# Layer 0's input: transposed in DRAM and normalised there by broadcast factors, in place of transposes on TensorE

### What is the reference?

```python
h = jnp.maximum(_layernorm(x, axis=-1), 0.0)
x = x + _L0_gnn_ref(h, adj, ...)      # layers 0 and 1
h = jnp.maximum(_layernorm(x, axis=-1), 0.0)
x = x + _L1_gnn_ref(h, adj, ...)      # layers 2 and 3

def _layernorm(x, axis=-1, eps=1e-05):
    m = jnp.mean(x, axis=axis, keepdims=True)
    v = jnp.var(x, axis=axis, keepdims=True)
    return (x - m) / jnp.sqrt(v + eps)

# layers 0 and 1, for each layer
u = jnp.einsum('bid,bjd->bij', h, h) / temper
delta = jax.nn.softmax(u, axis=-1) * adjacency_matrix
attn = delta / (jnp.sum(delta, axis=-1, keepdims=True) + 1e-10)
ctx = (attn * upper) @ (h @ wl.T + b_l) + diag * (h @ ws.T + b_s) + (attn * lower) @ (h @ wr.T + b_r)
h = relu(layernorm(ctx) * g + beta)
```

### Which lines change?

From the second pair on, x comes in transposed as a further input `x_t` (made on the host, as `adj_t` is), into a part of `wraw` that is free once the weights have been split. The factor and the offset of each node are written to DRAM and read back broadcast to all partitions, and GpSimd multiplies and adds them to the transposed x. ScalarE then writes `hThi` and the ReLU in place. The first pair still transposes, in borrowed PSUM banks. T of layer 0 stands earlier in the list for graph 0, the statistics of x move by half a layer, and the jobs of a turn fall from 202 to 196, which shifts the banks.

```diff
-        out += [("F", 0, l)] + [("H", 0, l)] + [("Z", 1, 0)] * (l == 0)
-        out += [("D", 0, l), ("T", 1, l), ("K", 0, l)]
+        out += [("F", 0, l)] + [("H", 0, l)]
+        out += [("D", 0, l)] + [("T", 1, l)] + [("T", 0, 0)] * none_left(l, last) + [("K", 0, l)]
...
-        out += [("F", 1, l)] + [("X", 0, 0), ("Z", 0, 0)] * (l == LAYERS - 1 and not last) + [("N", 0, 1)] * (l == 1)
+        out += [("F", 1, l)] + [("X", 0, 0)] * (l == LAYERS - 2 and not last) + [("X", 1, 0)] * none_left(l, last) + [("N", 0, 1)] * (l == 1)
...
-        out += [("T", 0, nxt)] * (not none_next) + [("K", 1, l)] + [("E", 0, nxt)] * (nxt in SOFT and not none_next) + ends[1]
-        out += [("X", 1, 0)] * none_left(l, last)
+        out += [("T", 0, nxt)] * (nxt > 0) + [("K", 1, l)] + [("E", 0, nxt)] * (nxt in SOFT and not none_next) + ends[1]
...
-BESIDE = {(1, 1): (0, 1), (0, 2): (1, 1), (1, LAYERS - 1): (0, 0)}
+BESIDE = {(1, 1): (0, 1), (0, 2): (1, 1), (1, LAYERS - 2): (0, 0), (1, LAYERS - 1): (1, 0)}
...
         if s == "T":
-            return [("T", b, l, c) for c in range(NC)]
+            return [("T", b, l, c) for c in range(NC) if l]
...
+        late = wraw[:, :, :, :].rearrange("p w c d -> p (w c d)")
+        xt = late[:, 0:NC * S].rearrange("p (c s) -> p c s", s=S)
+        x_rows = late[:, NC * S:(NC + 2) * S].rearrange("p (k s) -> p k s", s=S)
+        def by_rows(a):
+            return a.rearrange("p (t q) -> p t q", t=NT)
+        def of_rows(k):
+            return x_rows[:, k, :].rearrange("p (q t) -> p t q", t=NT)
...
# SyncE
+            def load_late(b, it):
+                if b == 0 and it == 0:
+                    for s in range(3):
+                        sp.wait_ge(w_split[s], LAYERS)
+                else:
+                    sp.wait_ge(htlo_done.sem, htlo_done.at(it, (1 - b, 0, NC - 1)))
+                sp.dma_start(xt, x_t[(it + 1) * 2 + b].rearrange("(c p) s -> p c s", p=P)).then_inc(xt_in.sem, 16)
+                sp.wait_ge(xoff_done.sem, xoff_done.at(it, (b, 0)))
+                sp.wait_ge(xroot_done.sem, xroot_done.at(it, (b, 0)))
+                for k, which in enumerate(("root", "off")):
+                    sp.dma_start(x_rows_kept[b, k].rearrange("(p t) -> p t", t=NT), xvec[which][:, b, 0, :]).then_inc(x_rows_out.sem, 16)
+                sp.wait_ge(x_rows_out.sem, x_rows_out.at(it, b))
+                sp.dma_start(x_rows, x_rows_kept[b:b + 1].partition_broadcast(P)).then_inc(x_rows_in.sem, 16)
...
+                if (s, b, l) == ("L", 1, LAYERS - 2) and not last:
+                    load_late(0, it)
+                if (s, b) == ("X", 1):
+                    load_late(1, it)
...
# TensorE
+            def first_input(b):
+                pe.wait_ge(first_norm, (b + 1) * NT)
+                if b:
+                    pe.wait_ge(exp_done.sem, exp_done.at(0, (0, 0, NT - 1)))
+                    pe.wait_ge(vlo_done.sem, vlo_done.at(0, (0, 0, 2 * NT - 1)))
+                    pe.wait_ge(hs_done.sem, hs_done.at(0, (0, 0, NT - 1)))
+                for c in range(NC):
+                    dst = bank[lent[("T", b, 0, c)]]
+                    for t in range(NT):
+                        ins = pe.transpose(dst[:, t * P:(t + 1) * P], n[:, t, c * P:(c + 1) * P], ident[:, :])
+                    ins.then_inc(first_t, 1)
...
# ScalarE
+                if s == "T" and in_xt(b, l, it, last):
+                    act.wait_ge(full["V"].sem, full["V"].at(ago(it, b), (b, LAYERS - 1, NT - 1)))
                     for c in range(NC):
+                        act.wait_ge(xadd_done.sem, xadd_done.at(ago(it, b), (b, c)))
+                        act.activation(hthi[b][:, c, :], xt[:, c, :], ACT.Relu).then_inc(hthi_done.sem, 1)
+                        act.activation(xt[:, c, :], xt[:, c, :], ACT.Relu).then_inc(relu_done.sem, 1)
...
-                        if i == 2 and (b, l) == (0, 0) and not in_first(it):
-                            normalise_x(1, 0, it, last)
...
-                        if t == NT - 1 and beside:
-                            normalise_x(*beside, it, last)
+                        if t == NT - 1 and beside and beside[1]:
+                            normalise_x(*beside, last)
...
# GpSimd
+            def normalise_xt(b, it):
+                pool.wait_ge(xt_in.sem, xt_in.at(it, b))
+                pool.wait_ge(x_rows_in.sem, x_rows_in.at(it, b))
+                for c in range(NC):
+                    pool.tensor_tensor(by_rows(xt[:, c, :]), by_rows(xt[:, c, :]), of_rows(0), ALU.mult).then_inc(xmul_done.sem, 1)
+                    pool.wait_ge(xmul_done.sem, xmul_done.at(it, (b, c)))
+                    pool.tensor_tensor(by_rows(xt[:, c, :]), by_rows(xt[:, c, :]), of_rows(1), ALU.add).then_inc(xadd_done.sem, 1)
...
# GpSimd, at the end of section E of an exponential layer
                     ins.then_inc(adjl2_done.sem, 1)
+                    if b == 0 and none_left(l, last):
+                        normalise_xt(0, it)
...
+                if (s, b, l) == ("H", 0, 0) and not in_first(it):
+                    normalise_xt(1, ago(it, 1))
```

More of the change, by code:

```diff
@@ L109, in at, with program @@
         return (it + 1) * (self.turn * self.step) + (self.index[key] + 1 - back + (self.lead - earlier) * self.turn) * self.step
-def program(nc, x, adj, adj_t, wl, bl, ws, bs, wr, br, ln_w, ln_b, w_left, w_right, w_lin, b_lin, ln_a, ln_b2, norm_t, out):
+def program(nc, x, x_t, adj, adj_t, wl, bl, ws, bs, wr, br, ln_w, ln_b, w_left, w_right, w_lin, b_lin, ln_a, ln_b2, norm_t, out):
     G, S, D = x.shape
@@ L166, in group_of @@
         return both[:, 1, c, S - group_width(kind, t):S]
+    lent = {("T", b, 0, c): bank_of[("U", b, 0, c)] for b in range(2) for c in range(NC)}
     def occupants(order):
@@ L218, in program @@
         wraw = sb("wraw", [P, 3, NC, D])
+        late = wraw[:, :, :, :].rearrange("p w c d -> p (w c d)")
[5 more added lines that the diff above has]
+            return x_rows[:, k, :].rearrange("p (q t) -> p t q", t=NT)
+        x_rows_kept = nc.dram_tensor("x_rows_kept", (2, 2, S), F32, kind="Internal").ap()
         w_kept = nc.dram_tensor("w_kept", (LAYERS, 3, P, 2, NC, D), F32, kind="Internal").ap()
@@ L238, in program @@
         x_in = [[signal(f"x_in{b}_{h}", ["x"], 16, 1) for h in range(2)] for b in range(2)]
+        LATE, LATE_KEYS = [0, 1], [(b, c) for b in (0, 1) for c in range(NC)]
+        xt_in = signal("xT_in", LATE, 16)
+        x_rows_out = signal("x_rows_out", LATE, 32)
+        x_rows_in = signal("x_rows_in", LATE, 16)
+        xmul_done = signal("xmul_done", LATE_KEYS)
+        xadd_done = signal("xadd_done", LATE_KEYS)
+        first_norm = ctx.enter_context(nc.semaphore("first_norm"))
+        first_t = ctx.enter_context(nc.semaphore("first_T"))
         adj_in = [signal(f"adj_in{b}", ["a"], 16, 1) for b in range(2)]
@@ L252, in program @@
         full = {k: signal("full_" + k, ROW_KEYS if k == "U" else [(b, l, i) for kk, b, l, i in jobs if kk == k], 1,
-                          {"T": NC, "U": 1}.get(k, 0))
+                          {"U": 1}.get(k, 0))
                 for k in ("T", "U", "M", "V", "HS", "D", "C", "UA", "UB")}
@@ L313, in program @@
         z_one = [(b, ph) for s, b, ph in LOOP if s == "Z"]
+        assert all(ph == 1 for b, ph in z_one)
         xstats_done = signal("xstats_done", x_keys, 1, 2 * NT)
@@ L318, in program @@
         xoff_done = signal("xoff_done", x_one, 1, 2)
-        xnorm_done = signal("xnorm_done", [(b, ph, t) for b, ph in z_one for t in range(NT)], 1, NT)
+        xnorm_done = signal("xnorm_done", [(b, ph, t) for b, ph in z_one for t in range(NT)])
         empties = {"T": relu_done, "U": exp_done, "M": mlo_done, "V": vlo_done, "HS": hs_done,
@@ L359, in in_first, with in_xt @@
             return isinstance(it, int) and it <= 0
-        def x_turn(it, b, ph):
-            return ago(it, (b, ph) == (1, 0))
+        def in_xt(b, l, it, last):
+            return None if l else not (last is None or b and in_first(it))
         def beside_of(s, b, l, it, last):
             if s == "F" and (b, l) == (0, 0) and in_first(it):
-                return (1, 0)
-            return BESIDE.get((b, l)) if s == "F" and not (last and l == LAYERS - 1) else None
+                return (1, 0, -1)
+            found = (*BESIDE[b, l], it) if s == "F" and (b, l) in BESIDE else None
+            return None if found and last and found[1] == 0 else found
         def guest_of(s, b, l, it):
@@ L417, in load_adjt @@
                 sp.dma_start(adjt[b][:, :, :], adj_t[pair * 2 + b].rearrange("(t p) s -> p t s", p=P)).then_inc(adjt_in[b].sem, 16)
-            for s in (*bias_in, gb_in, *stored):
+            def load_late(b, it):
[11 more added lines that the diff above has]
+                sp.dma_start(x_rows, x_rows_kept[b:b + 1].partition_broadcast(P)).then_inc(x_rows_in.sem, 16)
+            for s in (*bias_in, gb_in, *stored, xt_in, x_rows_out, x_rows_in):
                 s.credit(sp)
@@ L548, in complete_scores @@
```

(64 more changed lines are left out.)

### Where does the old version spend its time?

One profiled execution on the slowest core, in us unless ns is written; L12 is line 12 of the kernel. 1 busy time (PEld: TensorE's weight loads), 2 busy tenths in 40 slices (PEclk: granted clock), 3 DMA queues, 4 the chain that ended last, 5 costly groups with the idle time before them and its releaser, 6 DMA issues.

```text
span 2548.5 us, 39534 instructions
## 1 busy us (share of the span) xinstructions
PE 2498.9 (98%) x14496; PEld 2381.1 (93%) x14496; DVE 1754.0 (69%) x4620; ACT 1096.0 (43%) x2093; POOL 1048.3 (41%) x1174
## 2 busy tenths in 40 slices
PE   7999999999999999999999999999999999999997
PEld 6998999999999999999999999999999999999897
DVE  4786577865768567785577856778567785677756
ACT  4443444444444434434443344434444443444443
POOL 3245541354314543245431555225452253523444
PEclk9999999999999999999999999999999999999999
DMA  6202141111311212121221212212123021331110
GB/s 218 94 13 106 71 151 66 72 57 51 134 66 72 75 65 101 66 90 60 83 89 57 91 60 102 90 37 90 60 102 107 20 91 59 111 108 37 39 59 26
DMA packets 80912, 200.48 MB, mean 79 GB/s; under 512 B 6480, under 2 KB 39760, under 8 KB 80720
## 3 DMA queue, kind: packets, MB, share of 16 engines
q1 hardware_dynamic: 80720, 197.95, 22.6%
HBM read 171.19 MB, written 26.74 MB: 78 GB/s over the span
## 4 chain that ended last, share of the span: by engine, by line
PE 74%; DVE 15%; ACT 4%; POOL 4%; issue 2%; DVEq 0%; ACTq 0%; POOLq 0%
PE bank L518 70%; PE bank L562 3%; DVE n L1017 2%; DVE n L1014 2%; DVE stats L1028 2%; DVE n L1010 1%; ACT n L684 1%; DVE xstats L812 1%; DVE e L913 1%; ACT n L690 1%; DVE x L863 1%; DVE vlo L798 1%; ACT e L695 1%; POOL hs L1102 1%; PE bank L619 1%
## 5 line engine op out<-in xcount | busy, mean ns | idle before, releaser
L518 PE MATMUL bank<-whi,hThi 128*128 128x384 f32 x1536 | 520.9, 339 | 5.1 <-ACT e L695 2.9
L518 PE MATMUL bank<-wlo,hThi 128*128 128x384 f32 x1536 | 517.6, 337 | 0.0
L518 PE MATMUL bank<-whi,hTlo 128*128 128x384 f32 x1536 | 517.5, 337 | 0.0
L1119 POOL TENSOR_TENSOR hTlo<-hTf,hThi 128x512 fp32r<-128x512 f32 x192 | 249.5, 1307 | 318.4 <-ACT hTf L733 311.7
L518 PEld LDWEIGHTS bank<-whi,hThi 128*128 128x128 f32 x1536 | 289.7, 189 | 7.4 <-issue 3.6
L518 PEld LDWEIGHTS bank<-wlo,hThi 128*128 128x128 f32 x1536 | 289.9, 189 | 1.4
L518 PEld LDWEIGHTS bank<-whi,hTlo 128*128 128x128 f32 x1536 | 289.6, 189 | 0.0
L737 ACT ACTIVATE vhi<-bank 128x512 fp32r<-128x512 f32 x192 | 113.1, 595 | 385.6 <-PE bank L518 385.6
L518 PE MATMUL bank<-vhi,hThi 128*128 128x256 f32 (+1 forms) x768 | 240.3, 313 | 5.5 <-issue 5.5
L518 PE MATMUL bank<-vhi,hTlo 128*128 128x256 f32 (+1 forms) x768 | 237.2, 309 | 0.0
L518 PE MATMUL bank<-vlo,hThi 128*128 128x256 f32 (+1 forms) x768 | 237.0, 309 | 0.0
(11 more groups left out here) (133 smaller groups left out, 6081.0 us busy)
## 6 DMA issues: line engine op xcount, KB each, us to landing
whi<-w_kept SPq DMA_DIRECT2D x84, 576.0 KB, 3.9
wlo<-w_kept SPq DMA_DIRECT2D x84, 576.0 KB, 4.9
adjT<-in_adj_t_dram SPq DMA_DIRECT2D x16, 1024.0 KB, 7.4
adj<-in_adj_dram SPq DMA_DIRECT2D x16, 1024.0 KB, 9.5
xin<-in_x_dram SPq DMA_DIRECT2D x32, 384.0 KB, 3.2
out_dram<-x SPq DMA_DIRECT2D x32, 384.0 KB, 2.9
w_kept<-whi SPq DMA_DIRECT2D x12, 576.0 KB, 5.6
w_kept<-wlo SPq DMA_DIRECT2D x12, 576.0 KB, 6.3
```

Source lines behind the costliest of these rows:

```text
L518: ins = pe.matmul(dst, a, c, start=(k == 0), stop=(k == total - 1))
L1119: pool.tensor_tensor(htlo[b][:, c, :], htf[:, relu_done.index[(b, l, c)] % HRING, :], hthi[b][:, c, :].bitcast(F32), ALU.subtract).then_in ...
```

### How long did it take before?

| what | value |
|---|---|
| median of three runs | 2550.09 us (2550.07 to 2550.48) |
| the profiled execution | 2550.22 us |
| its span in the profile | 2548.5 us |
| TensorE matmul busy | 2498.9 us, 98% |
| VectorE (DVE) busy | 1754.0 us, 69% |
| ScalarE (ACT) busy | 1096.0 us, 43% |
| GpSimd (POOL) busy | 1048.3 us, 41% |
| granted TensorE clock, mean | 0.995 |
| share of TensorE in the chain that ended last | 74% |

### What happened to the run time?

Change in run time: -0.2%.

The change makes the kernel a little faster: 2544.53 us (2542.81 to 2547.12, 14 runs) against 2549.91 us (2548.69 to 2550.49, 14 runs) for the kernel before on the same chips. The ratio is 0.998, with a 95% interval of 0.9973 to 0.9987. That is 5.4 us where 19 us were forecast; the time lies above the forecast range.

What follows compares the result with a forecast made beforehand. The prediction took TensorE to bound the kernel. From 2550.1 us it took off 21.1 us for transposes and added 2 us for the first pair: 2531 us, 2526 to 2541 us in 8 of 10 cases.

Steps and rivals of the forecast that it cites:

- The likeliest outcome named: Whole kernel: faster by over 0.2%, chance 0.88, against 0.05 for within 0.2% and 0.07 for slower by over 0.2%.
- What bounds the kernel: TensorE, busy for 98% of the span: an instruction taken off it shortens the time unless a new wait grows.
- What a transpose is worth: TensorE, behind the first pair: 168 of 768 transposes go, at 0.126 us each, saving 21.1 us.
- That graph 1's passes run in the shadow of other work: GpSimd's six passes for graph 1, estimated at 8 us, run during the value products, far ahead of use.
- That graph 0's passes end about when the first score block arrives: GpSimd's 8 us for graph 0, ahead of layer 3's score additions; the last attention row hides what is left.
- the layer's second graph: Layer 3: transposes no longer cover the wait for the last attention row, but ScalarE's normalising pass leaves its chain too.
- 2 us for the first pair: The first pair borrows banks and waits for the hs evictions: about 2 us, once.
- The way to slower that was named: GpSimd's passes or the load before them delay graph 0's score additions 8 us in each of seven pairs: 2585 us.

### Why was the prediction wrong?

The forecast was 2531 us, 2526 to 2541 us; the kernel took 2544.53 us, 5.4 us less than before and not 19 us less. The direction and what gives the gain were right. The step that failed was to call GpSimd's passes for graph 1 (the multiplications and additions that normalise its transposed input) free because they end far ahead of their use: they slow VectorE's operations beside them, and that cost 8.7 us. The likeliest outcome named, faster by over 0.2%, was met by the medians (0.21%, interval 0.13 to 0.27%), which says nothing for the sum behind it.

**What bounds the kernel: right.** TensorE is busy for 98% of the span before and after, and what left it shortened the time. With graph 1's passes, and graph 0's in the first pair, cut to four columns each it took 2532.6 us, 17.7 us below the kernel before.

**What a transpose is worth: mis-sized.** The forecast took the group's busy time, 96.6 us for 768, or 0.126 us each, and so 21.1 us for 168. From the start of the first of 12 to the start of the matmul behind them it is 1.23 us, or 0.102 us each, and so 17.2 us; with 0.08 us that the matmul behind them gains it is 18.4 us. The forecast was 3 to 4 us too high here.

**That graph 1's passes run in the shadow of other work: wrong, and the main cause of the missing gain.** They do end in time for their own user. But GpSimd's passes and VectorE's operations on two SBUF tiles hold each other up: `attTlo<-e,attThi`, the remainder of the transposed attention, took 0.68 us beside no pass, and in the median 1.59 us beside one (28 of these operations, those that a pass overlapped for more than a quarter of their time; the seven that had begun before the pass took 0.77 us, and there the pass waited). VectorE, which has hardly a gap in this stretch, ended its last `attTlo` so late that TensorE's context product of graph 0 stood for some 0.6 us. Its delay then carried on through the normalising of that product: ScalarE's part of it began 6.0 us after graph 1's first score product before, and 9.8 us after it now, so ScalarE's first exponential of graph 1 came late, and the bank that the fifth value product of graph 1 needs was free some 0.45 us late (0.83 us in one pair). In seven pairs that is 4.5 + 4.2 = 8.7 us, about half of what all the transposes gave, and about all that graph 1's own (8.6 us) gave. With graph 1's passes cut to four columns the kernel took 2535.6 us and both waits were gone; with the passes replaced by power operations that kept GpSimd as busy on hardly any data it took 2536.7 us, and they were gone too. So it is the traffic and not the occupation, and the lost cover of the transposes alone would have cost nothing. Whether the passes alone would have cost anything, with the 1.23 us of transposes still standing ahead of the context product, was not tried.

**That graph 0's passes end about when the first score block arrives: right in six pairs, wrong in the first.** In a later pair they end 1.5 us ahead of the first score addition, and they hold VectorE up nowhere: what it does beside them reads PSUM, 0.69 us before and after for the commonest operation. In the layer's second graph, whose context product the transposes of the next graph no longer cover, no new wait appeared, as the forecast expected. In the first pair the transposed input can be loaded only after the weights of layer 3 have been split, the passes start at 285.9 us, and the first score addition is held up by 8 us, of which 3.05 us reach TensorE. With those passes cut to four columns there, the time fell by another 3.0 us, to 2532.6 us. The forecast had allowed 2 us for the first pair, for another reason: its transposes, now in borrowed banks, wait there for the evictions of `hs` (the values on the diagonal), and that came to 0.9 us.

**The way to slower that was named** had graph 0's score additions held up by 8 us in each of seven pairs, 56 us. It happened in one pair, with 3 us; the loss that counted came from an engine that the forecast had not priced at all, VectorE.

The forecast's own terms, mended: 2549.9 - 17.2 + 8.7 + 3.05 + 0.9 = 2545.4 us, against 2544.5 us measured. The 0.9 us between them is about the 1.0 us of small gains that the matched traces show besides.

### What carries over to other kernels?

Before work is moved to GpSimd, list what VectorE does at that time: here a pass was free where VectorE's operations beside it read PSUM, and dear where they read two SBUF tiles and VectorE had no time to lose. Read what an instruction in a pipelined stream costs from the distance of starts, not from the busy time of a group that comes in short bursts. A transfer into a buffer that something else uses at the start can have its worst turn in the first pass through the loop, as here, where 3.05 us were lost; look at that one by itself.

### What was not expected?

The power operations are recorded at 1.09 us each and read SBUF, and yet no VectorE operation beside them is longer: `attTlo<-e,attThi` is 0.677 us in the median beside them, as elsewhere. The Trainium skill, "SBUF — State Buffer", under "Terms", says that the port pair which the two engines share is held for the full instruction and that the loser blocks. That fits the passes, where an `attTlo` that starts within a pass ends 0.5 to 0.6 us after the pass does (992.41 + 1.59 = 994.00 us, against 991.43 + 2.02 = 993.45 us); it doesn't fit the power operations, and there the measurement decides: if they hold the pair at all, it is for less than what the trace records as the instruction.

Undisturbed, a pass took 1.55 us where GpSimd's other operations of the same size took 1.30 us; the factors of a pass are read with a step of four elements. That the step is the reason was not tried.
